# A graph-network kernel: the middle stage's re-transpose, row terms and roots regrouped, half of the input's statistics taken in the first layer

## The chip, the cores and the metric

The kernel runs on one core of a Trainium2 chip. The metric is the device time of one execution in microseconds (us); lower is better. The core's engines run their own instruction streams and meet at semaphores: TensorE (PE; PEld is its weight load), VectorE (DVE), ScalarE (ACT), GpSimd (POOL) and SyncE (SP), which here only issues transfers.

## The reference

`x` has 50,000 rows of 128 numbers, and there are 50,000 edges with 64 attributes each. `src` and `dst` name the two ends of an edge. Two layers are applied, each on the normalized and rectified state, each added to it:

```python
h = jnp.maximum(_layernorm(x), 0.0)
# layer 0
hid = jax.nn.relu(h[src] @ W1 + b1); pred = hid @ W2 + b2
res = x_child[dst] - pred
agg = segment_sum(res, src) / jnp.maximum(cnt, 1.0)[:, None]
y = h + (agg @ Wu + bu)
x = x + layernorm(y) * gamma + beta
# layer 1
h = jnp.maximum(_layernorm(x), 0.0)
msg = l2_normalize(concat([h[src], edge_attr], axis=1))
agg = segment_sum(msg, dst) / jnp.maximum(counts, 1.0)[:, None]
x = x + l2_normalize(agg @ W.T + b)
```

All tensors are float32. `_layernorm` divides by `sqrt(var + 1e-5)`.

## The kernel before

Nodes and edges are both cut into 98 units of 512 rows; a unit is G = 4 tiles of 128 rows. The program has five stages with a barrier of all engines after each: the set-up (tables, zeroed sums, a projected child table), the first layer's edge stage (names with `l0_`; sums of child rows by `src`, and counts), the **middle stage** (names with `up_`), the second layer's sums, and the output.

The edge stage works on edge units of 512 edges: GpSimd gathers child rows (L390), VectorE finds repeated keys among them (L352, L854), TensorE adds them up (L371), ScalarE copies the result (L382) and GpSimd scatters it with addition (L401). `dst` is sorted, and an index beyond the 6,250 rows of `x_child` takes its last row, so only the first 36 edge units (nine turns of four; the number is worked out at run time) are gathered. The other edges are only counted by node, with one-hot rows (L284, L286) and a product on TensorE (L329). Seven of the nine turns carry a "side" job on top, which counts the other units and orders the edges for the second layer. Behind the last turn VectorE works out one over the counts, each node's weight for the last child row, and the plan of the second layer's steps (L933 to L1027), on which the stage's end waits; SyncE stores `last_weights`, `has_rows` and `far_rows` (L818) meanwhile.

The middle stage does everything that belongs to one node: it normalizes and rectifies `x`, runs the two-layer network of layer 0 on it, adds the sums, normalizes again, adds gamma and beta and the input, takes the third statistics, rectifies, multiplies with layer 1's weights, and stores the message with its length. It is a software pipeline written out by hand: every engine has a function `step(at)` that calls its pieces for different units, by the offsets

```python
(LOAD_X, STATS_X, ROOT_X, H0, LOAD_W, MLP, LOAD_S, Y, Z, X1, STATS_1, ROOT_1, H1, MSG, SCALE)
    = (13, 12, 11, 10, 10, 9, 9, 8, 7, 6, 5, 4, 3, 2, 1)
```

One step thus advances some fourteen units by one piece each. The steps run in a hardware loop of eight steps a turn, with the pipeline's filling and emptying written out around it. No scheduler moves anything: the order on each engine is the order of the code.

The pieces that the change touches, for one unit. On VectorE: `Y` adds the sums, scaled, to what TensorE accumulated (L1272, reads `ps_c` or `ps_e` as `proj_bank`); three statistics, each four `bn_stats` (L337) and four `bn_aggr` (L345), of `x` (STATS_X), of Y's result, and of the new state (STATS_1); a reciprocal for each (L1264 twice, L1284), `neg_1` (L1282), `shift_x` (L1321); and last `norm` (L1341), which waits for ScalarE's `len_s`. On ScalarE: the copy `ht_s` (L1419), two passes over the transposed `h1` (L1425, L1426), H0, the rectified input (L1434), the hidden layer's relu (L1442), H1 (L1452), the scaled message (L1460), `len_s` (L1468), then three square roots (L1413), each of which waits for its variance. On TensorE: two sets of four transposes (L1353, L1361), four one-column sums of squares (L1369), the row terms that open the sums' bank (L1378), W1 (L1381) with a rank-one term (L1383), then the input brought back from its transposed form by a float32 product with the identity (L1386), the message (L1394) and the second weights (L1401). 

## Time and profile before

| | us |
|---|---|
| median of 3 runs | 2575.19 |
| lowest and highest run | 2569.45, 2575.19 |
| the profiled execution | 2578.0 |
| its span in the trace | 2576.3 |
| set-up | 0 to 127.4 |
| first layer's edge stage | 127.4 to 640.9 |
| middle stage | 640.9 to about 1440 |
| second layer's sums | about 1440 to 2310 |
| output | 2310 to the end |

The stages' bounds are read off the timeline, where SyncE and ScalarE start the next stage's first instruction. An engine's busy share has to be read within a stage: over the whole span TensorE is busy 77%, VectorE 71%, GpSimd 55% and ScalarE 52%, but no stage looks like that mean. What lies between span and execution (1.7 us) is the same for every version.

### The profile page before, as it was taken

The numbers are of one execution on the slowest core, as the hardware profiler recorded it, in microseconds if no ns is written. First come the engines' busy times: TensorE is split into PE (matmuls) and PEld (weight loads), VectorE is DVE, ScalarE is ACT, GpSimd is POOL, SyncE is SP. The second block draws the span as 40 slices with busy tenths as digits, with TensorE's granted clock in tenths as the row PEclk, the third lists the DMA queues.
The fourth block names the chain that finished last, engine by engine and source line by source line (L and its number), as shares of the span: only waits on it lengthen the run. The fifth ranks groups of instructions, "written<-read, shape, count | busy, mean of one in ns | idle before, by whom it ended". The sixth has DMA issues, their size and how long they took to land. (4 is left out here: it accounts for less than half of the span.)

```text
span 2576.3 us, 54205 instructions
## 1 busy us (share of the span) xinstructions
PE 1971.4 (77%) x10387; PEld 1471.6 (57%) x10416; DVE 1819.4 (71%) x7596; ACT 1334.5 (52%) x4998; POOL 1420.7 (55%) x1409
## 2 busy tenths in 40 slices
PE   4437788882899999999998256676776667769998
PEld 3325555562577676667777234444444444449998
DVE  6586666657899999999999034555555555657888
ACT  1101222220598888888888355555543333108888
POOL 1088888886165555555556688888875543001111
PEclk8566666666899999999999556676666766775555
DMA  6844444445355555555554323344443433239998
GB/s 231 323 89 76 86 80 79 86 71 79 97 154 159 149 150 152 152 154 153 155 160 143 76 64 86 94 105 106 110 113 90 103 93 85 68 98 283 310 305 272
DMA packets 315046, 350.30 MB, mean 136 GB/s; under 512 B 85572, under 2 KB 228397, under 8 KB 313085
## 3 DMA queue, kind: packets, MB, share of 16 engines
q1 hardware_dynamic: 208045, 246.28, 31.7%
q0 software_dynamic: 52928, 63.19, 13.1%
q10 hardware_dynamic: 53904, 39.21, 5.0%
q14 instruction: 140, 1.15, 0.2%
q8 instruction: 29, 0.48, 0.1%
HBM read 191.37 MB, written 157.16 MB: 135 GB/s over the span
## 5 line engine op out<-in xcount | busy, mean ns | idle before, releaser
L1252 POOL DMA_INDIRECT rec<-up_edge_s,up_put x392 | 410.5, 1047 | 363.1 <-issue 264.5
L1541 POOL DMA_INDIRECT l_raw<-node_msg,l_raw x392 | 404.8, 1033 | 113.6 <-issue 102.6
L1698 ACT ACTIVATE l_msgs<-l_raw,l_inv_len 128x193 f32<-128x193 f32 x392 | 146.4, 445 | 402.3 <-POOL l_inv_len L1549 181.6
L1648 PE MATMUL ps_b<-l_msgs,l_hots 128*128 x392 | 175.0, 544 | 202.8 <-DVE l_sums L1584 202.3
L401 POOL DMA_INDIRECT sum<-l_combined,l_put x144 | 246.2, 1710 | 46.8 <-issue 44.6
L390 POOL DMA_INDIRECT l_taken<-child_proj,l_take x148 | 166.2, 1123 | 162.0 <-DVE l_take L844 117.2
L1648 PEld LDWEIGHTS ps_b<-l_msgs,l_hots 128*128 128x128 f32 x392 | 90.1, 283 | 280.1 <-issue 279.6
L1584 DVE SCALAR_TENSOR_TENSOR l_sums<-l_sums,keep,ps_b 128x194 f32 x196 | 81.7, 417 | 198.5 <-issue 118.7
L1648 PE MATMUL ps_a<-l_msgs,l_hots 128*128 x392 | 156.0, 495 | 72.9 <-DVE l_hots L1574 45.4
L371 PE MATMUL ps_sum<-l_taken,l_marks 128*128 128x128 bf16 x1080 | 112.2, 297 | 118.3 <-DMA l_taken<-child_proj,l_take 118.3
L1849 PE MATMUL ps_sum<-we_s,out_edge_t 65*128 65x128 f32 x784 | 187.4, 421 | 0.0
L1648 PE MATMUL ps_cnt<-l_msgs,l_hots 128*128 x392 | 157.4, 498 | 34.3 <-DVE l_sums L1584 30.2
L1849 PEld LDWEIGHTS ps_sum<-we_s,out_edge_t 65*128 65x128 f32 x784 | 179.2, 334 | 0.0
L1549 POOL TENSOR_TENSOR l_inv_len<-l_len,l_minus_half 128x4 f32<-128x4 f32 x98 | 107.9, 1101 | 127.5 <-ACT l_len L1689 114.4
L371 PEld LDWEIGHTS ps_sum<-l_taken,l_marks 128*128 128x128 bf16 x1080 | 104.6, 139 | 126.2 <-issue 115.8
L382 ACT COPY l_combined<-ps_sum 128x512 f32<-128x512 f32 x36 | 21.1, 585 | 274.7 <-PE ps_sum L371 232.2
L1434 ACT ACTIVATE up_y_s<-up_x_s,up_shift_x,up_rs_x 128x128 f32<-128x128 f32 x392 | 161.9, 493 | 0.0
L1648 PEld LDWEIGHTS ps_a<-l_msgs,l_hots 128*128 128x128 f32 x392 | 89.9, 276 | 112.8 <-issue 101.8
L1648 PE MATMUL ps_c<-l_msgs,l_hots 128*128 x392 | 149.3, 477 | 1.2
L1764 POOL TENSOR_TENSOR out_res_s<-out_res_s,kept 128x128 f32<-128x128 f32 x50 | 24.2, 484 | 226.2 <-ACT out_res_s L1872 226.2
L1648 PEld LDWEIGHTS ps_cnt<-l_msgs,l_hots 128*128 128x128 f32 x392 | 87.5, 270 | 88.0 <-issue 79.6
L1381 PE MATMUL ps_b<-up_ht_s,w_s 128*128 128x512 f32 x196 | 116.4, 677 | 27.1 <-ACT up_ht_s L1419 26.8
(286 smaller groups left out, 5533.9 us busy)
## 6 DMA issues: line engine op xcount, KB each, us to landing
sum<-l_sums SPq DMA_DIRECT2D x98, 388.0 KB
out_s_s<-sum SPq DMA_DIRECT2D x98, 388.0 KB, 4.7
node_msg<-up_msg_s SPq DMA_DIRECT2D x98, 258.0 KB, 2.7
sum<-zeros_big ACTq DMA_DIRECT2D x14, 1792.0 KB, 9.6
up_x_s<-in_x SPq DMA_DIRECT2D x98, 256.0 KB, 3.3
up_s_s<-sum SPq DMA_DIRECT2D x98, 256.0 KB, 3.0
out<-out_res_s SPq DMA_DIRECT2D x98, 256.0 KB, 3.6
up_edge_s<-in_edges SPq DMA_DIRECT2D x98, 132.0 KB, 3.3
```

The lines of the kernel that those rows point to most:

```text
L371: ins = nc.tensor.matmul(ps_sum[u.c2][:, to * D:(to + 1) * D], marks[:, u.c2, SQ[b] + to * P:SQ[b] + (to + 1) * P], rows[:, u.c, b, part * ...
L390: nc.gpsimd.indirect_dma_start(rows[:, u.c, k, :], None, source[:, :], bass.IndirectOffsetOnAxis(ap=take[:, u.c, k:k + 1], axis=0)).then_i ...
L401: nc.gpsimd.indirect_dma_start(target[:, :], bass.IndirectOffsetOnAxis(ap=put[:, u.c, k:k + 1], axis=0), combined[:, u.c2, k * D:(k + 1) * ...
L1252: nc.gpsimd.indirect_dma_start(rec[:, :], bass.IndirectOffsetOnAxis(ap=put[:, u.c4, k:k + 1], axis=0), edge_s[:, u.c4, k * RW:(k + 1) * RW ...
L1381: nc.tensor.matmul(ps_b[:, :], w1_s[:, :], ht_s[:, :], start=True, stop=False)
L1434: ins = nc.scalar.activation(y_s[:, u.c, cols], x_s[:, u.c, cols], ACT.Relu, bias=shift_x[:, u.c, k:k + 1], scale=rs_x[:, u.c, k:k + 1])
L1541: nc.gpsimd.indirect_dma_start(raw[:, u.c, k, 0:TW], None, node_msg[:, :], bass.IndirectOffsetOnAxis(ap=raw[:, u.c, k, TW + EC:TW + EC + 1 ...
L1549: nc.gpsimd.tensor_tensor(inv_len[:, u.c4, :], len2[:, u.c4, :], minus_half[:, :], ALU.pow).then_inc(inv_ready, 1)
L1584: nc.vector.scalar_tensor_tensor(out=at, in0=at, scalar=keep[:, bass.ds(k, 1)], in1=step_banks[c % 4][:, 0:MW], op0=ALU.mult, op1=ALU.add) ...
L1648: nc.tensor.matmul(step_banks[c % 4][:, 0:MW], hots[:, h % 2, c, :], msgs[:, bass.ds(slots[c], MW)], start=True, stop=True).then_inc(step_ ...
L1698: nc.scalar.activation(msgs[:, (u.c * G + k) * MW:(u.c * G + k) * MW + TW + EC], raw[:, u.c, k, 0:TW + EC], ACT.Copy, scale=inv_len[:, u.c ...
L1849: ins = nc.tensor.matmul(edge_banks[u.c2][:, k * D:(k + 1) * D], edge_t[:, u.c2, k * P:(k + 1) * P], we_s[:, :], start=True, stop=True)
```

## The change

It has five parts.

1. In the middle stage TensorE brings the input back with `is_transpose=True` (one instruction per tile where the float32 product had two). These four now open the sums' bank, and the row terms follow them. The row terms are now 51 rows of bfloat16 (each number in three parts, and both the weights and the rows in parts) in place of nine rows of float32. SyncE loads them with three transfers a step where it had two.
2. The three square roots of a step become one, over 12 columns, or over 8 in steps without `x` statistics. It waits for all the variances of the step. VectorE takes one reciprocal, in the next step behind Y.
3. The statistics of `x` for the even units (49 of 98) are taken in the first layer's edge stage, seven units in each of the seven side turns, two or one in each step. For this SyncE loads these units there too (256 KB each, 12.8 MB in all). Root, reciprocal and shift for all of them are one instruction each behind the turns. The middle stage's H0 reads them by a register for even units.
4. At the edge stage's end VectorE splits the weights in three (five instructions of 98x512) before it builds the plan; SyncE stores eight transfers in place of twelve.
5. SyncE's twelve small transfers of row terms leave the set-up; the new rows are written by 60 small ones in the edge stage's first step, and VectorE splits them at the set-up's end.

```diff
@@ middle stage, TensorE
                     if u := at.ahead(MLP):
-                        pe.wait_ge(w_in[u.c4], u.n4 * 48 + 48)
+                        pe.wait_ge(w_in[u.c4], u.n4 * 64 + 64)
                         if due(u.r - 1):
                             pe.wait_ge(y_ready, u.r - 1)
-
-                        nc.tensor.matmul(proj_bank[u.c2][:, :], weight_s[:, u.c4, :], row_terms[:, :],
-                                         start=True, stop=False)
                         pe.wait_ge(ht_ready, u.r + 1)
                         nc.tensor.matmul(ps_b[:, :], w1_s[:, :], ht_s[:, :], start=True, stop=False)
...
                         for k in range(G):
                             nc.tensor.matmul(proj_bank[u.c2][:, k * D:(k + 1) * D],
-                                             ht_s[:, k * P:(k + 1) * P], ident[:, :],
-                                             start=False, stop=False)
+                                             ht_s[:, k * P:(k + 1) * P], ident[:, :], is_transpose=True,
+                                             start=(k == 0), stop=False, skip_group_check=True)
+                        nc.tensor.matmul(proj_bank[u.c2][:, :], weight_s[:, u.c4, :], row_terms[:, :],
+                                         start=False, stop=False, skip_group_check=True)
@@ middle stage, ScalarE
-                def root(mv, sd, u, var_ready, root_ready):
-
-                    act.wait_ge(var_ready, u.r + 1)
-                    nc.scalar.activation(sd[:, u.c, :], mv[:, u.c, :, 1], ACT.Sqrt,
-                                         bias=eps_col[:, 0:1]).then_inc(root_ready, 1)
+                def root(at):
+
+                    kinds = rooted(at)
+                    for kind, ahead, ready in ((OF_1, STATS_1, var_1), (OF_Y, Y, var_y), (OF_X, STATS_X, var_x)):
+                        if (u := at.ahead(ahead)) and kinds and kinds.start <= kind < kinds.stop:
+                            act.wait_ge(ready, odds(u) if kind == OF_X else u.r + 1)
+                    if kinds:
+                        nc.scalar.activation(sd[:, at.c, kinds, :], mv[:, at.c, kinds, :, 1], ACT.Sqrt,
+                                             bias=eps_col[:, 0:1]).then_inc(roots, 1)
...
                             cols = slice(k * D, (k + 1) * D)
+                            if u.c % 2:
+                                shift, scale = shift_x[:, u.c, k:k + 1], rs[:, slot(u, STATS_X), OF_X, k:k + 1]
+                            else:
+                                even = bass.ds((u.n * (WIDE // 2) + u.c // 2) * G + k, 1)
+                                shift, scale = shift_even[:, even], rs_even[:, even]
                             ins = nc.scalar.activation(y_s[:, u.c, cols], x_s[:, u.c, cols], ACT.Relu,
-                                                       bias=shift_x[:, u.c, k:k + 1],
-                                                       scale=rs_x[:, u.c, k:k + 1])
+                                                       bias=shift, scale=scale)
@@ middle stage, VectorE
-                    if u := at.ahead(STATS_X):
+                    if (u := at.ahead(STATS_X)) and u.c % 2:
                         dve.wait_ge(x_in[u.c], u.n * 16 + 16)
                         norm_stats(x_s[:, u.c, :], st_x, u, bn_x, dve)
@@ first layer's side turns, VectorE
+                    for j in range(*EVEN_PARTS[c]):
+                        if j < 3:
+                            dve.wait_ge(x_in[j], n * 32 - 16)
+                        else:
+                            dve.wait_ge(x_in[j % 4], n * 32 if j > 3 else n * 16)
+                        dve.nop(nofuse=True)
+                        for k in range(G):
+                            ins = nc.vector.bn_stats(st_even[:, j % 2, k, :], x_s[:, j % 4, k, :])
+                        ins.then_inc(x_seen, 1)
@@ first layer's end, VectorE, before the plan
+                dve.wait_ge(even_root, 1)
+                nc.vector.reciprocal(rs_even[:, :], rs_even[:, :]).then_inc(even_inv, 1)
...
+                dve.wait_ge(weight_copied, 1)
+                for p in range(SPLIT):
+                    if p:
+                        dve.wait_ge(weight_split, 2 * p - 1)
+                        nc.vector.tensor_tensor(weight_out_s[0:WT, :, :], weight_out_s[0:WT, :, :],
+                                                terms_s[0:WT, :, p - 1, :], ALU.subtract).then_inc(weight_split, 1)
+                        dve.wait_ge(weight_split, 2 * p)
+                    nc.vector.tensor_copy(terms_s[0:WT, :, p, :], weight_out_s[0:WT, :, :]).then_inc(weight_split, 1)
```

Three places show what now stands where. (Line numbers of the changed program differ from those of the kernel before.) The first is TensorE in one step of the middle stage, before, from the row terms of one step to the sums of squares of the next one, ahead of which the loop comes round to the row terms again:

```order
L1378 MATMUL ps_c<-row_terms,up_weight_s 128x512
L1381 MATMUL ps_b<-up_ht_s,w_s 128x512
L1383 MATMUL ps_b<-up_far_s,one_row 128x512
L1386 MATMUL ps_c<-ident,up_ht_s 128x128 x4
L1394 MATMUL ps_sum<-wn_s,up_h1t_s 128x128 x4
L1401 MATMUL ps_c<-neg_wc_s,up_act_s 128x128 x4
L1353 MATMUL ps_a<-ident,up_y_s 128x128 x4
L1361 MATMUL ps_e<-ident,up_h_s 128x128 x4
L1369 MATMUL ps_cnt<-ones,up_sq_s 128x1 x4
```

and the same step of the changed program:

```order
L1473 MATMUL ps_b<-up_ht_s,w_s 128x512
L1475 MATMUL ps_b<-up_far_s,one_row 128x512
L1478 MATMUL ps_c<-ident,up_ht_s 128x128 x4
L1481 MATMUL ps_c<-row_terms,up_weight_s 128x512
L1488 MATMUL ps_sum<-wn_s,up_h1t_s 128x128 x4
L1495 MATMUL ps_c<-neg_wc_s,up_act_s 128x128 x4
L1448 MATMUL ps_a<-ident,up_y_s 128x128 x4
L1456 MATMUL ps_e<-ident,up_h_s 128x128 x4
L1464 MATMUL ps_cnt<-ones,up_sq_s 128x1 x4
```

The row terms (L1378, now L1481) moved from the step's first place to behind the transposes of `up_ht_s`; W1 (L1381, now L1473) now follows the sums of squares directly.

The second is VectorE in one step of the middle stage. Before, its beginning and its end were these (statistics of Y's result, gamma, beta and the new state stand between):

```order
L1272 SCALAR_TENSOR_TENSOR up_y_s<-up_s_s,inv_cnt,ps_c 128x128 x4
L1264 RECIPROCAL up_rs_y<-up_sd_y 128x4
L1282 TENSOR_SCALAR up_neg<-up_mv 128x4
L1284 RECIPROCAL up_rs<-up_sd 128x4
L1264 RECIPROCAL up_rs_x<-up_sd_x 128x4
```

```order
L337 BN_STATS up_st<-up_x_s 128x6 x4
L345 BN_AGGR up_mv_y<-up_st_y 128x2 x4
L337 BN_STATS up_st_x<-up_x_s 128x6 x4
L345 BN_AGGR up_mv<-up_st 128x2 x4
L345 BN_AGGR up_mv_x<-up_st_x 128x2 x4
L1341 TENSOR_TENSOR up_msg_s<-up_len_s,up_rs 128x4
```

In the changed program a step without `x` statistics is this one, whole:

```order
L1372 SCALAR_TENSOR_TENSOR up_y_s<-up_s_s,inv_cnt,ps_c 128x128 x4
L1364 RECIPROCAL up_rs<-up_sd 128x12
L1380 TENSOR_SCALAR up_neg<-up_mv 128x4
L345 BN_STATS up_st_y<-up_y_s 128x6 x4
L1389 SCALAR_TENSOR_TENSOR up_y_s<-up_y_s,up_mv,gamma_s 128x128 x4
L1397 TENSOR_TENSOR up_x_s<-up_x_s,beta_s 128x512
L1409 SCALAR_TENSOR_TENSOR kept<-up_y_s,up_rs,up_x_s 128x128 x4
L1416 SCALAR_TENSOR_TENSOR up_shift_x<-up_mv,up_rs 128x4
L345 BN_STATS up_st<-up_x_s 128x6 x4
L353 BN_AGGR up_mv<-up_st_y 128x2 x4
L353 BN_AGGR up_mv<-up_st 128x2 x4
L1436 TENSOR_TENSOR up_msg_s<-up_len_s,up_rs 128x4
```

Three reciprocals became one of 128x12, and the `bn_stats` and the `bn_aggr` of `up_st_x` are gone from this step; in the next one they stand where they stood, the reciprocal has eight columns, and `up_shift_x` is gone.

The third is ScalarE from one step's message to the next step's rectified input, before:

```order
L1460 ACTIVATE up_msg_s<-ps_sum,up_rs 128x128 x4
L1468 ACTIVATE up_len_s<-ps_cnt 128x4
L1413 ACTIVATE up_sd_y<-up_mv_y,eps_col 128x4
L1413 ACTIVATE up_sd<-up_mv,eps_col 128x4
L1413 ACTIVATE up_sd_x<-up_mv_x,eps_col 128x4
L1419 COPY up_ht_s<-ps_a 128x512
L1425 ACTIVATE up_sq_s<-ps_e 128x512
L1426 COPY up_h1t_s<-ps_e 128x512
L1434 ACTIVATE up_y_s<-up_x_s,up_shift_x,up_rs_x 128x128 x4
```

and now:

```order
L1563 ACTIVATE up_msg_s<-ps_sum,up_rs 128x128 x4
L1571 ACTIVATE up_len_s<-ps_cnt 128x4
L1511 ACTIVATE up_sd<-up_mv,eps_col 128x12
L1517 COPY up_ht_s<-ps_a 128x512
L1523 ACTIVATE up_sq_s<-ps_e 128x512
L1524 COPY up_h1t_s<-ps_e 128x512
L1538 ACTIVATE up_y_s<-up_x_s,shift_even,rs_even 128x128 x4
```

One root (128x12 here, 128x8 in the next step) stands in the place of three, between `up_len_s` and the copy `up_ht_s`, and H0 of an even unit reads `shift_even` and `rs_even`.

## Rows read from the trace of the kernel before

**Rows 1.** Windows: busy time per engine, granted clock, DMA share, GB/s, by stage.

```profile
127.40:640.90 513.50, 357.19 (x2679) 252.04 (x2707) 356.67 (x1338) 95.23 (x166) 412.37 (x292) 0.66 0.45 80
640.90:1440.00 799.10, 748.45 (x4410) 557.59 (x4410) 723.15 (x4214) 655.32 (x1961) 435.73 (x490) 0.91 0.51 147
...
2310.00:2576.00 266.00, 251.41 (x1176) 250.72 (x1176) 205.90 (x784) 222.00 (x1078) 46.97 (x98) 0.50 0.92 291
```

**Rows 2.** Timeline, VectorE, one step of the middle stage, and a turn's start.

```profile
1003.69 1.12 DVE L1272 SCALAR_TENSOR_TENSOR up_y_s<-up_s_s,inv_cnt,ps_c 128x128 f32<-128x128 f32 x4 [0.30 <-issue]
1004.73 0.17 DVE L1264 RECIPROCAL up_rs_y<-up_sd_y 128x4 f32<-128x4 f32 x1
...
1005.01 0.84 DVE L337 BATCH_NORM_STATS2 up_st_y<-up_y_s 128x6 f32<-128x128 f32 x4
...
1009.60 0.84 DVE L337 BATCH_NORM_STATS2 up_st_x<-up_x_s 128x6 f32<-128x128 f32 x4
1010.36 0.36 DVE L345 BATCH_NORM_AGGREGATE up_mv<-up_st 128x2 f32<-128x6 f32 x4
1010.63 0.35 DVE L345 BATCH_NORM_AGGREGATE up_mv_x<-up_st_x 128x2 f32<-128x6 f32 x4
1010.90 0.13 DVE L1341 TENSOR_TENSOR up_msg_s<-up_len_s,up_rs 128x4 f32<-128x4 f32 x1
1010.98 1.12 DVE L1272 SCALAR_TENSOR_TENSOR up_y_s<-up_s_s,inv_cnt,ps_e 128x128 f32<-128x128 f32 x4
...
1021.61 0.61 DVE L1272 SCALAR_TENSOR_TENSOR up_y_s<-up_s_s,inv_cnt,ps_c 128x128 f32<-128x128 f32 x2 [3.29 <-issue]
```

**Rows 3.** Waits, all engines, 772 to 1288 us: total, times, longest.

```profile
ACT up_sd L1413 <- DVE up_mv L345: 43.0, 61, 0.7
...
DVE up_y_s L1272 <- issue: 30.8, 24, 3.3
```

**Rows 4.** Groups of instructions by form, VectorE, 772 to 1288 us.

```profile
L1302 DVE TENSOR_TENSOR up_x_s<-up_x_s,beta_s 128x512 f32<-128x512 f32 x66 | 45.0, 682 | 0.0
```

**Rows 5.** Timeline, ScalarE, the same stretch: one step's first root and length.

```profile
1011.02 0.30 ACT L1413 ACTIVATE up_sd_x<-up_mv_x,eps_col 128x4 f32<-128x4 f32 x1
...
1016.92 0.19 ACT L1468 ACTIVATE up_len_s<-ps_cnt 128x4 f32<-128x4 f32 x1
```

**Rows 6.** Groups of instructions by form, ScalarE, 772 to 1288 us.

```profile
L1452 ACT ACTIVATE up_h_s<-kept,up_neg 128x128 f32 x132 | 42.1, 398 | 0.0
L1452 ACT ACTIVATE up_h_s<-up_x_s,up_neg 128x128 f32<-128x128 f32 x132 | 42.0, 396 | 0.0
```

**Rows 7.** Timeline, TensorE, one step of the middle stage.

```profile
1002.54 0.60 PE L1353 MATMUL ps_a<-ident,up_y_s 128*128 128x128 f32 x4
...
1004.30 1.12 PE L1378 MATMUL ps_e<-row_terms,up_weight_s 9*128 9x512 f32 x2
...
1006.41 0.39 PE L1383 MATMUL ps_b<-up_far_s,one_row 1*128 1x512 bf16 x1
1006.72 1.16 PE L1386 MATMUL ps_e<-ident,up_ht_s 128*128 128x128 f32 x8
...
1009.50 0.60 PE L1353 MATMUL ps_a<-ident,up_y_s 128*128 128x128 f32 x4
```

**Rows 8.** Timeline, TensorE, a stretch of the middle stage at a lower clock.

```profile
1032.34 2.08 PE L1386 MATMUL ps_c<-ident,up_ht_s 128*128 128x128 f32 x8
```

**Rows 9.** Waits of VectorE in the first layer, 311 to 593 us.

```profile
DVE l_marks L854 <- PE ps_sum L371: 41.9, 11, 8.4
```

**Rows 10.** Timeline, VectorE, end of the first layer's edge stage.

```profile
625.12 2.60 DVE L979 RECIPROCAL inv_cnt<-inv_cnt 128x392 f32<-128x392 f32 x1
...
639.33 0.20 DVE L1027 TENSOR_SCALAR stores_due<-order_due_f 1x98 int32<-1x98 f32 x1
```

**Rows 11.** Timeline, SyncE, end of the set-up.

```profile
112.44 0.95 SPq L503 DMA_DIRECT2D row_terms<-row_s  x1
...
124.64 0.43 SPq L506 DMA_DIRECT2D row_terms<-in_bu  x1
```

More of the change, by code:

```diff
@@ L75 @@
 FIRST_TURNS = SIDES + 2
-TERMS = 2 * G + 1
+SPLIT = 3
+TERMS = SPLIT * (4 * G + 1)
+EVEN = UNITS // 2
+EVEN_SIDE = EVEN // SIDES
+EVEN_PARTS = ((0, 2), (2, 4), (4, 6), (6, 7))
+assert EVEN_SIDE * SIDES == EVEN and WIDE % 2 == 0
 FAR = 2.0 ** 100
@@ L789, in opening @@
                 def opening(r):
+                    if r == 0:
+                        for q in range(SPLIT):
+                            for k in range(G):
+                                block_k = slice(k * D, (k + 1) * D)
+                                for p in range(4):
+                                    row = q * 4 * G + k * 4 + p
+                                    part = slice(0, D) if p < SPLIT else slice(D, 2 * D)
+                                    sp.dma_start(row_terms[row:row + 1, block_k],
+                                                 row_parts[:, q, part]).then_inc(terms_in, 16)
+                                row = SPLIT * 4 * G + q
+                                sp.dma_start(row_terms[row:row + 1, block_k],
+                                             row_parts[:, q, 2 * D:3 * D]).then_inc(terms_in, 16)
                     if r == UNROLL - 1:
@@ L927, in side @@
                                   rest_hot_p, rest_hot_t)
+                    for j in range(*EVEN_PARTS[c]):
+                        if j < 3:
[3 more added lines that the diff above has]
+                        dve.nop(nofuse=True)
+                        for k in range(G):
+                            ins = nc.vector.bn_stats(st_even[:, j % 2, k, :], x_s[:, j % 4, k, :])
+                        ins.then_inc(x_seen, 1)
+                    for j in range(*EVEN_PARTS[c]):
+                        if j == 0:
+                            dve.wait_ge(even_kept, n)
+                        dve.wait_ge(x_seen, n * EVEN_SIDE + (j + 4 - EVEN_SIDE))
+                        dve.nop(nofuse=True)
+                        for k in range(G):
+                            ins = nc.vector.bn_aggr(mv_turn[:, j, k, :], st_even[:, j % 2, k, :])
+                        ins.then_inc(even_var, 1)
+                dve.sem_inc(x_seen, 3)
                 nc.vector.memset(lo_t[:, 1, :, :], 0.0)
@@ L968, in _ @@
                 nc.vector.tensor_tensor(rec_rows[:, :], start_f[:, :], row_i[:, 3, :], ALU.add).then_inc(row_step, 1)
+                for c in range(3):
+                    dve.wait_ge(keys_in[c], turns * 16 + 16)
                 dve.wait_ge(cnt_closed, 1)
@@ L1189, in x1_of, with inverted, odds, slot @@
                 return kept[:, bass.ds(u.place, 1), :].rearrange("p a f -> p (a f)") if u.stays else x1_s[:, u.d, :]
+            def inverted(at):
+                return 1 if isinstance(at.r, int) and at.r == 2 - STATS_X else at.r + STATS_X - 2
+            def odds(u):
+                return u.n * (WIDE // 2) + (u.c + 1) // 2
+            def slot(u, ahead):
+                return (u.c - ahead) % WIDE
+            def rooted(at):
+                units = at.ahead(STATS_1), at.ahead(Y), at.ahead(STATS_X)
+                kinds = [kind for kind, u in enumerate(units) if u and (kind != OF_X or u.c % 2)]
+                return slice(kinds[0], kinds[-1] + 1) if kinds else None
             def run(eng, step, lead):
@@ L1261, in _, with invert @@
             def _(dve):
-                def inverse(root, inv, u, root_ready, inv_ready):
-                    dve.wait_ge(root_ready, u.r + 1)
-                    nc.vector.reciprocal(inv[:, u.c, :], root[:, u.c, :]).then_inc(inv_ready, 1)
+                def invert(at):
+                    if kinds := rooted(Unit(at.r - 1, (at.c - 1) % WIDE, at.n - 1 if at.c == 0 else at.n, WIDE)):
+                        dve.wait_ge(roots, inverted(at))
+                        c = (at.c - 1) % WIDE
+                        nc.vector.reciprocal(rs[:, c, kinds, :], sd[:, c, kinds, :]).then_inc(inverses, 1)
                 def step(at):
@@ L1469, in step @@
                                              ACT.Sqrt).then_inc(len_ready, 1)
[L1470 to L1475 removed]
+                    root(at)
                 run(act, step, STATS_X)
```

166 lines of the change are left out of this document (93 added, 73 removed).

## The prediction

> **What bounds the kernel now.** I read the busy times by stage first [rows 1]. The middle stage lasts 799.1 us, and in it VectorE is busy 723.15, TensorE 748.45, ScalarE 655.32 and GpSimd 435.73. The reader should not take the largest of these for the bound: TensorE's busy time stretches when its clock falls or it waits inside a group. The timeline decides. In a full-clock step VectorE starts Y at 1003.69 and the next Y at 1010.98, 7.29 us later, with each instruction beginning as the one before ends [rows 2]. TensorE comes round in 6.96 us, from 1002.54 to 1009.50 [rows 7]. ScalarE stands idle for 43.0 us in 61 places for VectorE's last variance but one [rows 3]. So VectorE sets the step, and the others follow. Over the 516 us from 772 to 1288 the stage does 66 units [rows 4], 7.82 us each: 7.29, plus 30.8/66 = 0.47 in which VectorE waits for nothing visible, mostly 3 us where a loop turn begins [rows 2, 3], plus 0.06 for the rest. At 7.82 us 98 units take 766 us; the other 33 belong to the pipeline's filling and emptying. I count 95 full steps.
>
> **VectorE's step after the change.** The four small operations behind Y stood from 1004.73 to 1005.01, 0.28 us [rows 2]. One reciprocal and `neg_1` remain; two of four I put at 0.15, which saves 0.13 in each step. A unit's `bn_stats` of `x` hold 0.76 (1009.60 to 1010.36) and its `bn_aggr` 0.27 (1010.63 to 1010.90) [rows 2]. Every second step loses both: it would take 7.16 - 1.03 = 6.13 us, the others 7.16, and the mean 6.65.
>
> **ScalarE's loop.** The short step is so short that ScalarE may end it. VectorE's last instruction of a step waits for `len_s`, and ScalarE runs from its root (1011.02) to the end of `len_s` (1016.92 + 0.19) in 6.09 us without a pause [rows 5]. That root in turn waits for VectorE's last variance. Two of the three roots go, but they lay ahead of that chain, in the wait for VectorE; the one that stays is a part of the 6.09. From variance to `len_s` I add 0.04 for the wider root and 0.13 for the way from VectorE to ScalarE and back, and take 6.26 for the short step in place of 6.13. The mean of 7.16 and 6.26 is 6.71, 0.58 below 7.29. Over 95 steps that is **-55 us**. H0 of even units now reads scale and bias by a register. H1 does that with `kept`, and takes 398 ns against 396 where it doesn't [rows 6], so I add nothing; the bound from the other side is 0.4 us per even step, if each of the four paid 0.1, or +19 us.
>
> The Trainium skill speaks for the merging too: "VectorE: DVE Perf Modes", section "The TRN2 errata", says that operations on SBUF pay a fixed extra latency per instruction, so one wide root beats three narrow ones. The trace has 0.30 us for a root of four columns. By the rule ScalarE would win most of two such times a step, the short step would be VectorE's own 6.13, and the term -61; by the trace these two roots filled waiting time, and nothing is won by them.
>
> **TensorE's step.** The identity products, 1.16 us for eight instructions, become four transposes like L1353's, 0.60; the nine-row float32 terms, 1.12, become one bfloat16 instruction of 512 columns like L1383's, 0.39 [rows 7]. The latter has one row where the new one has 51; between the bounds 0.39 and 1.12 I take the former, since it shares type and columns. So 6.96 becomes 5.67, well under 6.71, and W1 no longer stands behind the terms. This gains nothing while VectorE leads. It helps where the clock is at 1.2 GHz: there the identity products took 2.08 against 1.16 [rows 7, 8]. Those stretches cost little now (within the 0.06 a unit and a part of the 0.47); I take **-3 us**, between 0 and -12.
>
> **The first layer pays.** There 49 units x 1.03 = 50 us of statistics are added, by the durations of [rows 2]. VectorE is busy 356.67 of 513.50 us and GpSimd, which moves the gathers and scatters, 412.37 [rows 1]. VectorE waits 41.9 us in 282 for TensorE's sums of gathered rows [rows 9], so it is behind the gathers, and 50 us fit in its 157 idle ones: in a side turn of four edge units 7.2 us. Nothing if all of it falls into the waits; I take **+4**, from 0 to +8, for steps in which the new block delays the next gather's indices. The 12.8 MB of loads are 25 GB/s over this stage beside 80 now, at a DMA share of 0.45 [rows 1]. The 60 small transfers that open the stage cost 26 us of SyncE at the 0.43 of the last one before, 63 at the mean of the twelve, (125.07 - 112.44)/12 = 1.05 [rows 11]. The keys of the fifth and later edge units stand behind them in SyncE's queue. At some 14 us an edge unit (513.5/36) four are enough cover for 56 us; above it a wait of up to 7 us would begin, which I hold within the +8.
>
> **Its end.** VectorE's chain ends at 639.53 and the stage at 640.90 [rows 1, 10], so all that stands in that chain counts. New are a reciprocal of 128x196, half of L979's 2.60 for 392 columns [rows 10], 1.30; one 196-column operation, 0.35; and five on 98x512, at 0.68 for that size [rows 4] less what the shorter overlaps leave, 3.2 together. The sum is 4.85, **+5 us** (+3 to +6). SyncE's eight stores lie beside the plan. The roots for these units lie in ScalarE's idle time (95.23 of 513.50 busy [rows 1]).
>
> **The set-up.** The twelve transfers end at 124.64 + 0.43 and the stage 2.3 us later [rows 1, 11]. They go, but the zeroing of the sums lands at about the same time, so I take **-1.5** (0 to -2).
>
> **The sum.** -55 - 3 + 4 + 5 - 1.5 = -50.5 on the profiled execution's 2578.0 is 2527.5. That execution stood 2.8 us above the median of 2575.19, so a median of about 2525 would follow. I put it at 2524.
>
> **Rivals.**
>
> *TensorE's clock falls (slower).* The granted clock means 0.91 over the middle stage and 0.50, the lower of the two levels (1.2 of 2.4 GHz), over the output stage, where TensorE is busy 251.41 of 266.00 us [rows 1]; a busy engine is thus not enough for the full level. The change takes the eight instructions of the identity products from each unit, adds four transposes, and leaves TensorE idle for 1 us in 6.71 where it had 0.33 in 7.29. At 1.2 GHz its step would be 5.67 x 2.08/1.16 = 10.2 us [rows 7, 8], 3.5 above 6.71. So it decides from 50/3.5 = 14 steps on that run at this level beyond those that do now: a mean of 0.84 for the stage in place of 0.91 takes the whole gain. At 0.75, some 31 steps more, the result would be 2524 + 109 = 2633. Against it speaks that the full level is held now with eight transposes a unit, and that the time of the step shrinks as the products do.
> The Trainium skill speaks against this change here: "TensorE: Matmul & The Clock Gate", Part 4, says that a transpose doesn't count as busy in the same way and that the full clock doesn't engage for it. The stage's 0.91 with eight transposes a unit neither confirms nor denies it. By that rule the 2633 would be the likelier.
>
> *The short steps aren't short.* The chain from ScalarE's root through TensorE's W1, relu and second weights to Y, or the register reads above, could end the short step later than 6.26. With half of its gain (0.45 us x 47) lost the time is 2524 + 21 = 2545. With all of it lost only 0.13 a step remains and the time is 2524 + 43 = 2567.
>
> *The first layer pays in full.* If VectorE's 50 us lay on the path of the gathers, 46 more than I took would come, 2570. The waits [rows 9] speak against it.
>
> *Nothing comes of it.* Y waits for TensorE or a transfer and takes the time that VectorE gives up: about 2578. Only 0.06 a unit of such waits is there now.
>
> **Chances.** The forecast's case 0.61 (2500 to 2545: without the wait for ScalarE and with -12 for the low clock it would be 2509, with the spread of 6 us of the runs 2503); short steps lost 0.15 (2545 to 2567); the first layer 0.07; nothing 0.04; the clock 0.13, two thirds of it above 2583. The range takes in the first two and part of the third: 2498 to 2567, with some 2 in 10 outside. A measurement can tell about 0.3%, 7.7 us, from no change. Faster: 0.61 + 0.15 + some of the others = 0.83. Within 0.3%: 0.08. Slower: 0.09.
>
> **What the next profile would show.** Right: Y to Y alternates between about 7.2 and 6.3 us on VectorE; the wait of ScalarE's root for the variance shrinks to nothing in short steps, and VectorE's `norm` waits a little for `len_s`; four transposes in place of `ident` products, 0.60; row terms near 0.4; the middle stage near 742 us; the first layer longer by 5 to 13. Wrong: a granted clock under 0.86 in the middle stage with W1 (L1381) near twice its time in many steps; GpSimd in the first layer waiting for `l_take`; Y released by TensorE's `proj_bank` in most steps.

## The result and the profile after

The changed kernel takes 2559.33 us (median of 10 runs, 2545.16 to 2567.53) where the kernel before takes 2575.19 (10 runs, 2569.45 to 2580.91). The ratio is 0.993, with a 95% interval from 0.991 to 0.995: 16 us faster, where 51 were forecast. The runs now spread over 22 us, those of before over 11. The profiled execution took 2567.53 us, at the upper end of that spread.

The windows by stage (as [rows 1]: busy time of PE, PEld, DVE, ACT and POOL, then granted clock, DMA share, GB/s) of the changed kernel follow, for the first layer's edge stage, the middle stage, the second layer's sums and the output:

```profile
123.10:652.10 529.00, 355.05 (x2679) 250.62 (x2707) 417.47 (x1737) 98.00 (x174) 415.32 (x292) 0.65 0.50 102
652.10:1427.50 775.40, 693.32 (x3920) 506.34 (x3920) 667.53 (x3583) 609.73 (x1769) 434.15 (x489) 0.87 0.53 152
1427.50:2300.10 872.60, 555.01 (x1568) 362.54 (x1568) 456.17 (x1081) 344.18 (x1764) 516.32 (x496) 0.67 0.36 91
2300.10:2565.80 265.70, 251.40 (x1176) 250.71 (x1176) 202.51 (x784) 221.26 (x1078) 46.67 (x98) 0.50 0.92 291
```

The stages took 127.4, 513.5, 800, 870.4 and 265 us before, by the same marks (the first load of each stage); they take 123.1, 529.0, 775.4, 872.6 and 265.7 now. So the set-up gave 4.3, the edge stage took 15.5, the middle stage gave 24.6, and the sums took 2.2. The granted clock of the middle stage fell from 0.91 to 0.87.

VectorE's Y marks the steps of the middle stage. Its timeline over one loop turn of the changed kernel, to be read against 1003.69, 1010.98 and 1021.61 in [rows 2]:

```profile
960.17 1.12 DVE L1372 SCALAR_TENSOR_TENSOR up_y_s<-up_s_s,inv_cnt,ps_c 128x128 f32<-128x128 f32 x4 [3.11 <-issue]
...
966.87 1.12 DVE L1372 SCALAR_TENSOR_TENSOR up_y_s<-up_s_s,inv_cnt,ps_e 128x128 f32<-128x128 f32 x4
...
975.67 1.12 DVE L1372 SCALAR_TENSOR_TENSOR up_y_s<-up_s_s,inv_cnt,ps_c 128x128 f32<-128x128 f32 x4 [1.61 <-PE ps_c L1495]
...
983.25 1.12 DVE L1372 SCALAR_TENSOR_TENSOR up_y_s<-up_s_s,inv_cnt,ps_e 128x128 f32<-128x128 f32 x4
...
990.55 1.12 DVE L1372 SCALAR_TENSOR_TENSOR up_y_s<-up_s_s,inv_cnt,ps_c 128x128 f32<-128x128 f32 x4
...
997.44 1.12 DVE L1372 SCALAR_TENSOR_TENSOR up_y_s<-up_s_s,inv_cnt,ps_e 128x128 f32<-128x128 f32 x4 [0.62 <-PE ps_e L1495]
...
1004.78 1.12 DVE L1372 SCALAR_TENSOR_TENSOR up_y_s<-up_s_s,inv_cnt,ps_c 128x128 f32<-128x128 f32 x4
...
1011.50 1.12 DVE L1372 SCALAR_TENSOR_TENSOR up_y_s<-up_s_s,inv_cnt,ps_e 128x128 f32<-128x128 f32 x4
...
1021.86 1.12 DVE L1372 SCALAR_TENSOR_TENSOR up_y_s<-up_s_s,inv_cnt,ps_c 128x128 f32<-128x128 f32 x4 [3.16 <-issue]
```

The reader should take differences. At the full clock the long steps are near the forecast's 7.16 (983.25 to 990.55 is 7.30), and this turn's short one stays 0.46 above its 6.26 (1004.78 to 1011.50 is 6.72). But 966.87 to 975.67 is 8.80, and Y there waits 1.61 for TensorE's second weights. The turn takes 61.69 us; one of before took 63.28, from this Y to the one at 1021.61 in [rows 2]:

```profile
958.33 1.12 DVE L1272 SCALAR_TENSOR_TENSOR up_y_s<-up_s_s,inv_cnt,ps_c 128x128 f32<-128x128 f32 x4 [3.00 <-issue]
```

TensorE in the long step, and then in a step at the full clock:

```profile
967.57 2.04 PE L1473 MATMUL ps_b<-up_ht_s,w_s 128*128 128x512 f32 x2 [2.95 <-ACT up_ht_s L1517]
...
970.08 1.11 PE L1478 MATMUL ps_c<-ident,up_ht_s 128*128 128x128 f32 x4
971.13 0.60 PE L1481 MATMUL ps_c<-row_terms,up_weight_s 51*128 51x512 bf16 x1
...
973.53 1.92 PE L1495 MATMUL ps_c<-neg_wc_s,up_act_s 128*128 128x128 f32 x8
```

```profile
1005.54 1.10 PE L1473 MATMUL ps_b<-up_ht_s,w_s 128*128 128x512 f32 x2
...
1006.89 0.66 PE L1478 MATMUL ps_e<-ident,up_ht_s 128*128 128x128 f32 x4
1007.48 0.39 PE L1481 MATMUL ps_e<-row_terms,up_weight_s 51*128 51x512 bf16 x1
```

The new work is priced rightly at the full clock: four transposes 0.66 (forecast 0.60), row terms of 51 rows 0.39. In the long step W1 waits 2.95 for `up_ht_s`, and what stands behind it takes nearly double (W1 2.04 against 1.10). The windows of 5 us around it show the clock between (last columns: granted clock, DMA share, GB/s):

```profile
960.00:965.00 5.00, 4.31 (x34) 3.79 (x33) 4.83 (x21) 3.46 (x12) 1.79 (x3) 1.00 0.65 193
965.00:970.00 5.00, 2.43 (x3) 0.60 (x3) 4.77 (x29) 3.28 (x8) 3.16 (x4) 0.56 0.38 120
970.00:975.00 5.00, 5.00 (x21) 4.15 (x21) 4.06 (x26) 3.25 (x11) 1.73 (x3) 0.50 0.53 148
975.00:980.00 5.00, 5.00 (x31) 3.62 (x30) 4.33 (x18) 3.09 (x7) 4.09 (x4) 0.91 0.77 210
980.00:985.00 5.00, 4.61 (x33) 3.45 (x32) 3.77 (x25) 4.38 (x15) 2.45 (x4) 1.00 0.37 116
```

TensorE worked 2.43 of 5 us, and the clock went from 1.00 to 0.56 and 0.50. The 2.95 us come from the turn's start: VectorE stands still for 3.11 before Y at 960.17, ScalarE's root waits for its variance, and the copy `up_ht_s` stands behind the root. The waits from 772 to 1288 us (as [rows 3]) of the changed kernel, and VectorE's only wait for TensorE in that stretch of the kernel before:

```profile
ACT up_sd L1511 <- DVE up_mv L353: 49.7, 43, 3.5
...
PE ps_b L1473 <- ACT up_ht_s L1517: 27.4, 29, 3.0
DVE up_y_s L1372 <- issue: 25.8, 9, 3.3
...
DVE up_y_s L1372 <- PE ps_e L1495: 13.0, 12, 2.1
...
DVE up_msg_s L1436 <- ACT up_len_s L1571: 6.9, 12, 1.2
DVE up_y_s L1372 <- PE ps_c L1495: 6.5, 4, 1.6
```

```profile
DVE up_y_s L1272 <- PE ps_c L1401: 1.0, 3, 0.5
```

VectorE now waits 19.5 us for TensorE (`ps_e` and `ps_c`) where it waited 1.0 before, and 6.9 for `len_s`, as was forecast for the short steps. In this stretch the granted clock was 0.93 before and 0.88 now.

The edge stage's end in VectorE's timeline, as [rows 10]:

```profile
636.56 1.37 DVE L1039 RECIPROCAL rs_even<-rs_even 128x196 f32<-128x196 f32 x1
637.96 0.36 DVE L1041 SCALAR_TENSOR_TENSOR shift_even<-l_mv_even,rs_even 128x196 f32<-128x196 f32 x1
638.44 0.43 DVE L1051 CAST l_keys<-l_keys 98x512 bf16<-98x512 f32 x1
638.91 0.69 DVE L1048 TENSOR_TENSOR l_keys<-l_keys 98x512 f32<-98x512 f32 x1
...
651.66 0.20 DVE L1095 TENSOR_SCALAR stores_due<-order_due_f 1x98 int32<-1x98 f32 x1
```

The reciprocal takes 1.37 (1.30 forecast) and the five split operations stand from 638.44 to 641.18, 2.74 (3.2 forecast); the plan still ends last, at 651.86.

### The profile page after: what moved, and what is told of

Its sections match the earlier page's. It is cut to its first block and busy times, and to the rows that moved or that the text cites. A ratio compares the mean times of both kernels' runs of the same rounds, so it can differ in the third digit from the quotient of the medians.

```text
span 2565.8 us, 53578 instructions
## 1 busy us (share of the span) xinstructions
PE 1911.9 (75%) x9897; PEld 1415.4 (55%) x9926; DVE 1822.5 (71%) x7368; ACT 1291.5 (50%) x4815; POOL 1423.9 (55%) x1409
## 5 line engine op out<-in xcount | busy, mean ns | idle before, releaser
L1473 PE MATMUL ps_b<-up_ht_s,w_s 128*128 128x512 f32 x196 | 118.8, 690 | 42.0 <-ACT up_ht_s L1517 35.0
L1488 PE MATMUL ps_sum<-wn_s,up_h1t_s 128*128 128x128 f32 x784 | 139.9, 333 | 9.4 <-ACT up_h1t_s L1524 9.4
L1488 PEld LDWEIGHTS ps_sum<-wn_s,up_h1t_s 128*128 128x128 f32 x784 | 118.4, 231 | 35.4 <-issue 35.4
```

The source lines that it names most:

```text
L1473: nc.tensor.matmul(ps_b[:, :], w1_s[:, :], ht_s[:, :], start=True, stop=False)
L1488: ins = nc.tensor.matmul(msg_bank[u.c2][:, k * D:(k + 1) * D], h1t_s[:, u.c2, k * P:(k + 1) * P], wn_s[:, :], start=True, stop=True)
```

## The experiments

All kernels are versions of the changed one, but for the eighth. The tables give the number of runs behind each median; each ratio is to runs of the kernel before taken beside them. In the tables the clock is that of 772 to 1288 us of the profiled execution, and the middle stage goes from its first load of `x` to its last store of messages (799.4 us before, 774.7 changed).

**1. The identity products back** (`e1_identity`).

```diff
-                                             ht_s[:, k * P:(k + 1) * P], ident[:, :], is_transpose=True,
+                                             ht_s[:, k * P:(k + 1) * P], ident[:, :],
```

> The changed kernel, with the float32 identity products back in the place of the four transposes (same place, opening the bank); everything else as changed. Theory A: in the changed kernel the middle stage's steps are as short as forecast at the full clock (6.66 and 7.19 us on VectorE), but the granted clock fell from 0.93 to 0.88 between 772 and 1288 us, because a transpose counts for less than a product, and steps of 8.4 to 8.8 us at 1.2 GHz take half of the gain. Then the clock goes back to about 0.93, the long steps become rarer and the time falls by 15 to 25 us to about 2535 to 2545. Theory B: the clock falls because TensorE has more idle time in a shorter step, whatever the kind of its work. Then 0.56 us more of work a step help half as much: 2545 to 2555. Theory C: the clock has nothing to do with these instructions: 2559 or, with a longer TensorE step at 1.2 GHz, 2560 to 2575.

**2. Four products as a fill** (`e2_fill_products`): work on constants, whose result is overwritten, ahead of the wait for the transposed input:

```diff
+                        for _ in range(4):
+                            nc.tensor.matmul(ps_b[:, 0:2 * P], ident[:, :].bitcast(BF16)[:, 0:P],
+                                             ident[:, :].bitcast(BF16), start=True, stop=True)
                         pe.wait_ge(ht_ready, u.r + 1)
```

> The changed kernel, with four bfloat16 products of 128x128 by 128x256 in each step of the middle stage, on constants, ahead of the wait for the transposed input, where the row terms stood before the change; their result is overwritten. Some 0.5 us of TensorE at the full clock. Theory A (kind of work counts) and B (idle time counts): the granted clock rises to 0.91 or more and the time falls to 2535 to 2550. Theory C: the clock stays at 0.88 and the steps at 1.2 GHz grow by up to 0.5 us: 2560 to 2570.

**3. Four transposes as a fill** (`e3_fill_transposes`), at the same place:

```diff
+                        for k in range(G):
+                            nc.tensor.transpose(ps_b[:, k * P:(k + 1) * P], ident[:, :], ident[:, :])
                         pe.wait_ge(ht_ready, u.r + 1)
```

> The same with four float32 transposes of a constant in place of the four products, 0.45 us of TensorE at the full clock by the other transposes of the step. Theory A: transposes don't hold the clock, so it stays at 0.88 or falls, and the time is 2560 to 2575. Theory B: as with the products, 2535 to 2550. Theory C: 2560 to 2570.

**4. All statistics of `x` in the middle stage** (`e4_all_x_in_middle`): the third part of the change undone.

```diff
-                    if (u := at.ahead(STATS_X)) and u.c % 2:
+                    if u := at.ahead(STATS_X):
...
-                kinds = [kind for kind, u in enumerate(units) if u and (kind != OF_X or u.c % 2)]
+                kinds = [kind for kind, u in enumerate(units) if u]
...
```

> The changed kernel, with the statistics of all units of x in the middle stage again (the first layer's loads, statistics and copies, the root, reciprocal and shift at its end are gone). The first layer's loop was 12 us longer in the changed kernel than before, and its end 3. If the moved statistics cost this, the stage falls back from 529 to about 515 us; if the 60 small transfers at its start do, it stays at 523 to 529. The middle stage's steps are then all near 7.2 us; with TensorE idle for longer in each the clock may fall too (B). Sum: middle stage 775 to 800, all in all 2545 to 2575.

These four ran side by side:

| kernel | median us (runs) | ratio to before, 95% | clock | middle stage us |
|---|---|---|---|---|
| 1 identity | 2558.88 (4) | 0.993 [0.991, 0.995] | 0.92 | 776.7 |
| 2 products | 2538.00 (4) | 0.986 [0.984, 0.988] | 0.95 | 751.1 |
| 3 transposes | 2539.85 (4) | 0.987 [0.984, 0.990] | 0.95 | 751.6 |
| 4 all `x` in the middle | 2594.52 (4) | 1.007 [1.005, 1.009] | 0.85 | 820.4 |

The fill gives 21 us (2559.33 against 2538.00) with instructions that compute nothing that is used, and transposes do it as well as products. Theory A, that a transpose holds the clock less than a product, falls; so does theory C. The first run is not what theory B expected: with the products back the clock rises to 0.92, but the time stays where theory C had it. Its long steps explain that in part: a step at 1.2 GHz is then longer by what the products cost there (8.7 us and more, where the changed kernel has 8.4 to 8.8), and VectorE waits for TensorE for 20.6 us in the stretch. The second kernel shows what the fill takes away; its waits, against 13.0 and 6.5 in the changed kernel:

```profile
DVE up_msg_s L1436 <- ACT up_len_s L1574: 8.7, 8, 1.6
...
DVE up_y_s L1372 <- PE ps_c L1498: 4.7, 7, 1.0
```

The windows from 772 to 1288 us of the second kernel, of the third, and of the fourth:

```profile
772.00:1288.00 516.00, 477.82 (x3075) 350.17 (x3075) 473.25 (x2551) 430.98 (x1258) 306.99 (x350) 0.95 0.56 163
```

```profile
772.00:1288.00 516.00, 479.56 (x3068) 355.40 (x3066) 472.71 (x2550) 430.59 (x1257) 307.97 (x350) 0.95 0.56 164
```

```profile
772.00:1288.00 516.00, 460.89 (x2564) 334.54 (x2562) 468.07 (x2626) 398.24 (x1155) 279.48 (x321) 0.85 0.53 150
```

In a turn of the second kernel one step in eight is still long, right behind the turn's start (1006.06 to 1014.02, 7.96):

```profile
999.36 1.12 DVE L1372 SCALAR_TENSOR_TENSOR up_y_s<-up_s_s,inv_cnt,ps_c 128x128 f32<-128x128 f32 x4 [3.10 <-issue]
...
1006.06 1.12 DVE L1372 SCALAR_TENSOR_TENSOR up_y_s<-up_s_s,inv_cnt,ps_e 128x128 f32<-128x128 f32 x4
...
1014.02 1.12 DVE L1372 SCALAR_TENSOR_TENSOR up_y_s<-up_s_s,inv_cnt,ps_c 128x128 f32<-128x128 f32 x4 [0.77 <-PE ps_c L1498]
...
1021.33 1.12 DVE L1372 SCALAR_TENSOR_TENSOR up_y_s<-up_s_s,inv_cnt,ps_e 128x128 f32<-128x128 f32 x4
...
1028.62 1.12 DVE L1372 SCALAR_TENSOR_TENSOR up_y_s<-up_s_s,inv_cnt,ps_c 128x128 f32<-128x128 f32 x4
...
1034.97 1.12 DVE L1372 SCALAR_TENSOR_TENSOR up_y_s<-up_s_s,inv_cnt,ps_e 128x128 f32<-128x128 f32 x4
...
1042.12 1.12 DVE L1372 SCALAR_TENSOR_TENSOR up_y_s<-up_s_s,inv_cnt,ps_c 128x128 f32<-128x128 f32 x4
...
1048.61 1.12 DVE L1372 SCALAR_TENSOR_TENSOR up_y_s<-up_s_s,inv_cnt,ps_e 128x128 f32<-128x128 f32 x4
...
1058.88 1.12 DVE L1372 SCALAR_TENSOR_TENSOR up_y_s<-up_s_s,inv_cnt,ps_c 128x128 f32<-128x128 f32 x4 [3.07 <-issue]
```

The others are 6.35 to 7.31, but for the last, which holds the pause, and the turn is 59.5 us. The fourth kernel was not expected to be slower than before. Its steps at the full clock are about 7.3 us, a little under the 7.30 to 7.80 in the trace of before. But the clock is 0.85, Y waits for TensorE for 13.4 us in the stretch (1.0 before), and VectorE stands still twice at a turn's start (below).

**5. One-row products as a fill** (`e5_fill_one_row`):

```diff
+                        for _ in range(2):
+                            nc.tensor.matmul(ps_b[:, :], one_row[:, :], far_s[:, u.c4, :], start=True, stop=True)
                         pe.wait_ge(ht_ready, u.r + 1)
```

> The changed kernel, with two bfloat16 products of one row by 512 columns ahead of the wait for the transposed input, as many columns as the four products of the fill before had. Theory B1: the clock fell because TensorE stood idle there, and any work that closes the gap holds it: clock near 0.95 from 772 to 1288 us, time 2535 to 2545. Theory B2: work that uses one of 128 rows does not hold it, though it takes the same time: clock near 0.88, time 2555 to 2570.

**6. The fourth kernel with the fill of the second** (`e6_all_x_in_middle_filled`).

```diff
-                    if (u := at.ahead(STATS_X)) and u.c % 2:
+                    if u := at.ahead(STATS_X):
...
+                        for _ in range(4):
...
```

> The fourth kernel (all statistics of x in the middle stage) with the four products of the second. If the 20 us by which that kernel was slower than the one before the change come from the clock alone (0.85 from 772 to 1288 us), the fill brings them back and more: clock 0.95, steps of 7.2 to 7.4 us, middle stage near 780, time 2550 to 2562. Then the moved statistics are worth 12 to 25 us by themselves. If the rest of the change has a cost of its own in the middle stage, the time stays above 2570.

**7. The fill at the step's end** (`e7_fill_at_end`):

```diff
                         ins.then_inc(proj_ready, 1)
+                        for _ in range(4):
+                            nc.tensor.matmul(ps_a[:, 0:2 * P], ident[:, :].bitcast(BF16)[:, 0:P],
+                                             ident[:, :].bitcast(BF16), start=True, stop=True)
```

> The changed kernel with the same four products at the end of the step, behind the second weights, where they stand ahead of the next transposes. If the amount of work in a step decides, as in the second kernel: 2535 to 2545. If the place decides (the wait for the transposed input), the clock stays near 0.88 and the transposes start later: 2555 to 2570.

**8. The kernel before with the fill** (`e9_before_filled`): the diff of experiment 2 on the kernel before.

> The kernel before the change with the same four products ahead of the wait for the transposed input. VectorE leads there with 7.3 to 7.8 us a step, and the clock is 0.93. If the fill is a gain of its own that has nothing to do with the change, 2555 to 2567. If it only gives back what the change loses, 2570 to 2580.

| kernel | median us (runs) | ratio to before, 95% | clock | middle stage us |
|---|---|---|---|---|
| 5 one row | 2548.67 (4) | 0.988 [0.986, 0.990] | 0.93 | 763.4 |
| 6 all `x` in the middle, filled | 2584.94 (10) | 1.003 [1.002, 1.004] | 0.93 | 806.4 |
| 7 at the end | 2549.67 (4) | 0.989 [0.986, 0.992] | 0.94 | 760.1 |
| 8 before, filled | 2578.29 (10) | 1.001 [1.000, 1.002] | 0.96 | 802.6 |

One-row products, and products at the other place, give half of the fill's gain each, between what the two theories expected; each form of fill raises the clock, and they differ in size. On the kernel before the fill gives nothing, though the clock rises to 0.96: Y waits for TensorE for 0.9 us in the stretch there, and for 1.0 without the fill, so the clock's falls cost next to nothing. The sixth run came out on the other side of its expectation: not the 2550 to 2562 of a loss by the clock alone, but above 2570, so this version has a cost of its own. Its waits show one part of it:

```profile
DVE up_st_y L345 <- issue: 10.6, 8, 1.9
```

VectorE stands still a second time in each turn, 1.3 us in the mean, before the first `bn_stats` behind Y, on top of its 3 us ahead of Y, and waits for nothing that the profile shows. The fourth kernel has the line too (9.6 us, 7 times). The step that holds it takes 8.6 us and more, and the next one, in which Y waits for TensorE, 8.5 to 8.8. Such waits are the other part, 10.5 us in the stretch. Why these versions have the second pause was not tried.

**9 to 12.** Twice the fill; the changed kernel with its loads in the first layer, but without the statistics there, so that the normalization of the even units is left out; a fill that is larger at a turn's start; and the identity products with the fill. The first and the third edit are shown against the second kernel, the other two against the changed one.

```diff
-                        for _ in range(4):
+                        for _ in range(8):
```

> The changed kernel with eight of the products in place of four, ahead of the wait for the transposed input. If what is lost is idle time of TensorE and four products don't close all of it, the clock rises from 0.95 towards 1.0 and the time falls to 2530 to 2536. If TensorE's step at the full clock (some 5.7 + 0.9 us) becomes the bound of the short steps of 6.3 to 6.7 us, 2540 to 2550.

```diff
-                        for k in range(G):
-                            ins = nc.vector.bn_stats(st_even[:, j % 2, k, :], x_s[:, j % 4, k, :])
-                        ins.then_inc(x_seen, 1)
+                        nc.vector.memset(st_even[:, j % 2, 0, 0:1], 1.0).then_inc(x_seen, 1)
...
-                        for k in range(G):
-                            ins = nc.vector.bn_aggr(mv_turn[:, j, k, :], st_even[:, j % 2, k, :])
-                        ins.then_inc(even_var, 1)
+                        nc.vector.memset(mv_turn[:, j, :, :], 1.0).then_inc(even_var, 1)
```

> The changed kernel, with its loads of x in the first layer, but with a memset of one number in place of each of the statistics there (so the normalization of even units is left out). From the fourth gather on to the end of the side turns the loop was 6 us longer with the moved statistics than without. If VectorE's 50 us cost this, by later indices for the gathers, the loop falls back by about 6; if the loads beside the gathers do, it stays. The middle stage is as in the changed kernel.

```diff
-                        for _ in range(4):
+                        for _ in range(12 if at.c == 0 else 8 if at.c == 1 else 4):
```

> The changed kernel with 12 products in the first step of a loop turn, 8 in the second, 4 in the others. With four in each, most steps that are still long are the second or third of a turn, behind the 3 us in which all engines stand still. If more work there keeps the clock up, these steps shrink from about 8 to 7.2 us and the time to 2525 to 2535. If the clock falls for the pause itself, whatever follows, 2536 to 2545.

```diff
-                                             ht_s[:, k * P:(k + 1) * P], ident[:, :], is_transpose=True,
+                                             ht_s[:, k * P:(k + 1) * P], ident[:, :],
...
+                        for _ in range(4):
...
```

> The identity products back (as in the first kernel) and the four products ahead of the wait: about the work that TensorE had before the change, under VectorE's shorter steps. If idle time alone decided, the clock is 0.95 or more and the time 2535 to 2542 as with the transposes and the fill. If TensorE's step, about 6.3 us at the full clock, now bounds the short steps, 2545 to 2560.

| kernel | median us (runs) | ratio to before, 95% | clock | middle stage us |
|---|---|---|---|---|
| 9 fill twice | 2537.91 (4) | 0.985 [0.983, 0.987] | 0.95 | 750.4 |
| 10 loads alone | 2541.49 (2) | 0.986 [0.983, 0.990] | 0.93 | 754.5 |
| 11 fill by place | 2542.15 (4) | 0.986 [0.984, 0.987] | 0.94 | 752.7 |
| 12 identity, filled | 2551.01 (4) | 0.990 [0.987, 0.992] | 0.94 | 764.7 |

More fill gives no more, neither in all steps nor at the turn's start; more work ahead of W1 does not remove the long step behind the pause. That the pause itself makes it is likely, but not shown. (The pause is VectorE's; the waits of ScalarE and TensorE, 3.20 and 2.95 us at the turn above, follow it a step later.) The identity products cost 13 us against the transposes when both have the fill. That is what the transposes of the change's first part are worth at a like clock, 0.94 and 0.95; the row terms were not tried apart.

For the first layer I compared the time from the fifth gather unit's start to the thirty-fourth's: 390.8 to 402.3 us in the nine kernels with the moved statistics (mean 396.1), 387.4 to 390.6 in the five without, the kernel before and its filled version and the loads alone (389.9) among them (mean 389.0). So VectorE's statistics cost about 7 us of the loop, and the loads next to nothing; single executions scatter by as much.

The tenth run also warns: its instructions in the middle stage are those of the changed kernel, and its profiled execution had 0.93 and 754.5 us where the changed kernel's had 0.88 and 774.7. Without a fill the clock differs from execution to execution. The mean clock of the whole program is kept for each of the changed kernel's ten runs: 0.711 to 0.718 in the three fastest (2545 to 2550 us) and 0.703 to 0.709 in the three slowest (2562 to 2568), though one run of 2559 has 0.717. So the table's clock and stage, which are of one execution each, have to be read beside the medians. Whether the other numbers in the tenth kernel's even units have a part in its clock was not tried.

## Why the prediction was wrong

- **The step on TensorE failed.** The prediction said of the shorter TensorE step that it "gains nothing while VectorE leads" and put its effect through the clock at -3 us, between 0 and -12. What the runs showed is a loss: 21 us by the medians that a fill gives back (2559.33 against 2538.00), 24 in the middle stage of the profiled executions (774.7 against 751.1). VectorE did not lead in every step: Y waits for TensorE for 19.5 us in 516, where it waited 1.0 before, and the fill takes this to 4.7 and the clock from 0.88 to 0.95. On the kernel before the same fill does nothing.
- **What uncovers the clock's falls is known in part only.** VectorE's step got shorter (0.58 us in the forecast), and so did TensorE's (1.29). The shorter step of VectorE alone is not the cause: in the fourth kernel VectorE's steps at the full clock are back at about 7.3 us, the clock is 0.85, and Y waits 13.4 us for TensorE, also in steps far from the pauses. The identity products alone raise the clock and win no time. Which part of TensorE's new step does it was not tried apart.
- **The rest of the middle stage.** Its forecast was 742 us; 774.7 were measured, and 751.1 with the fill. Some 9 us remain: in the second kernel VectorE still waits 4.7 us for TensorE and 8.7 for `len_s` in the stretch, each at some one place a turn.
- **The rival was priced well, but not believed.** It had 3.5 us a step and no gain left at a mean clock of 0.84 for the stage. Measured were 0.87 in place of 0.91: 8 steps of 98 by that reckoning, 28 us, near the 21 to 24. (Its sign, a clock under 0.86, was just missed.) The agreement has luck in it: in the trace 16 of 67 steps wait for TensorE, 0.6 to 2.1 us each. The rival stood at 0.13 as a case apart, and the sum had no share of it. That 2559 lies in the range is luck too: from 2545 on the range was there for short steps lost, and where the fill holds the clock they are short (6.3 to 6.7 in the second kernel).
- **The rule on transposes.** The rival's own reason was right in part only. What the runs show is that a fill of TensorE's waits raises the clock here, transposes included. The Trainium skill, "TensorE: Matmul & The Clock Gate", Part 4, says that transposes don't count as busy in the same way. Here four transposes as a fill, in a step that also has products, brought the mean clock to 0.95, as four products did, and the measurement decides.
- **VectorE and ScalarE were right at the full clock.** In the second kernel steps of 6.3 to 6.7 and 7.1 to 7.3 us alternate, for 6.26 and 7.16. The steps between 772 and 1288 us that lie wholly at the full clock, without those that hold the pause, take 7.50 us in the mean before and 6.84 in the second kernel; 0.58 less was forecast. The shortest of its turns there, without a long step, takes 57.87 us (Y at 763.60 and at 821.47), 7.23 a unit, and 0.58 under 7.82 is 7.24. The wide roots take 304 to 306 ns where the narrow ones took 297 to 301. The dynamic scale and bias cost nothing (494 ns by a register, 492 without).
- **The moved statistics carry the gain.** With the fill, undoing them costs 47 us (2584.94 against 2538.00); some 17 of these are an estimate for the second pause (10.6 us in 516, over a stage of 806). The other parts together give nothing by themselves: 1.003 [1.002, 1.004] with a fill, 1.007 [1.005, 1.009] without. Their saving in a step at the full clock is there (7.31 in the sixth kernel, 7.50 before; 0.13 was forecast), but the second pause and the waits for TensorE (10.5 us in the stretch) take it.
- **The first layer cost a little more.** +9 was forecast. It is +15.5 in the profiled execution; in all nine profiles with this code the stage takes 521 to 531 us, 524 in the mean, where the two profiles of the old code have 513 and 509. The loop has about 7 of it for the forecast's +4, and the end 4.3 for +5: from L979's reciprocal to the end of the plan it is 18.7 us where it was 14.4. The loop's start, up to the fifth gather unit, scatters between 60 and 67 us.
- **Set-up and second layer.** The set-up gave 4.3 for 1.5. Of this, 1.6 were there already when the zeroing was issued (111.74 against 113.39). The twelve transfers did bound the set-up, since the stage now starts 11.4 us behind that issue where it took 14.0. From the last store of messages to the output's first load the second layer's sums took 871.1 us before, 871.2 to 873.8 in the versions with the loads in the first layer and 869.7 to 871.1 in those without; no cause was sought.

The version that beats both is the second kernel, 2538.00 us: the change with four products as a fill. Eight products give the same, 2537.91.

## What to carry to other kernels

When the steps of two engines are shortened, look at which waits of the leading engine for the other they uncover. Here the clock's falls cost VectorE 1.0 us of waiting before and 19.5 after. A rival that is a matter of degree belongs into the sum with its share, not only into the list of cases. If TensorE waits at the same place in every step, a few instructions on constants there are a cheap test of what the clock costs, and may be worth keeping. A busy TensorE is no rule for the full clock, though: in the output stage it is busy for 251.40 of 265.70 us at a clock of 0.50.

## What the runs showed of the hardware that was not expected

- Four float32 transposes of a constant, 0.6 us a step, raised the mean granted clock from 0.88 to 0.95, like four bfloat16 products.
- Eight products as a fill cost no more time than four, and gave no more clock: 2537.91 and 2538.00 us, 0.95 in both. Two one-row products with as many columns as the four gave 0.93 and half of the gain, 2548.67 us.
- VectorE's pause at a loop turn's start, 3.0 to 3.3 us without a visible wait, became two pauses, of about 3 and 1.3 us, in the two kernels that took all statistics of `x` in the loop.
